# Layer 1 attention: stationary values and split transposed weights, 1/l applied with features on the partitions

## The edit

The transposed weights are kept as a high and a low part, both rounded: ScalarE copies the high part out of PSUM, VectorE subtracts for the low part. Two query blocks are taken together (PAIRS), and the values, [V high | V low | V high], are stationary: a product has 128 value columns stationary and up to 256 query columns moving, so the outputs stand with features on the partitions, high and low values' parts on two halves that GpSimd adds. 1/l is written to DRAM as a row and read back onto 64 partitions, and GpSimd multiplies by it. The outputs so need no transposes ahead of the projection. The transposes and values of a head are spread over the scores of the next. The copy of the keys' high part goes from ScalarE to GpSimd. The four small late loads share one semaphore.

```diff
 
-        PB, PT, NM, LS, RL, PBS = place(
-            8, ("PB", [P, 2, T], F32), ("PT", [P, 4, 512], F32), ("NM", [P, H1 * NT], F32),
-            ("LS", [P, H1 * NT], F32), ("RL", [P, H1 * NT], F32), ("PBS", [P, 2, T // 2], F32))
+        PB, LB, NM, LS, RL = place(8, ("PB", [P, 36 * P], F32), ("LB", [P, T], F32),
+                                   ("NM", [P, 2 * NT], F32), ("LS", [P, 2 * NT], F32), ("RL", [P, 2 * NT], F32))
+        PTH, PTL, KVS = place(
+            117, ("PTH", [P, 5, 512], F32R), ("PTL", [P, 5, 512], F32R), ("KVS", [P, NT, 3 * KVR], F32R))
+        LROW = nc.dram_tensor("l_rows", [2, T], F32)
...
+        ORDER = (7, 1, 6, 0, 5, 3, 4, 2)
+        S_SMALL, PT_BANKS, O_BANK = 4, (5, 6), 7
+        PAIRS = (3, 0, 2, 1)
+        PAIR_OF = (0, 0, 0, 0, 1, 2, 2, 2, 3, 3)
+        BANK_OF = (0, 1, 2, 3, 0, 0, 1, 2, 0, 1)
+        GROUPS = 10
+        DONE = (4, 5, 8, 10)
+        READY = (3, 4, 7, 8)
+        def past(eng, name, value):
+            if not (isinstance(value, int) and value <= 0):
+                eng.wait_ge(sem(name), value)
...
+        def group_parts(n):
+            j, b = PAIRS[PAIR_OF[n]], BANK_OF[n]
+            parts = [(k, t) for k in (2 * b, 2 * b + 1) for t in (2 * j, 2 * j + 1) if k <= t]
+            return [(k, t, i * P) for i, (k, t) in enumerate(parts)]
+        def group_width(n):
+            return len(group_parts(n)) * P
+        def a_transpose(pe, h, n):
+            pe.wait_ge(sem("a_p"), 8 * h + READY[PAIR_OF[n]])
+            past(pe, "a_pl", GROUPS * h + n - 1)
+            for k, t, c in group_parts(n):
+                last = nc.tensor.transpose(PS[:, PT_BANKS[n % 2], c:c + P], p_view(ORDER.index(t))[:, tile(k)], IDF[:, :])
+            last.then_inc(sem("a_t"), 1)
+        def a_values(pe, h, p, n):
+            pair = PAIR_OF[n]
+            j, b = PAIRS[pair], BANK_OF[n]
+            pe.wait_ge(sem("a_pl"), GROUPS * h + n + 1)
+            if b == 0:
+                past(pe, "a_oc", 8 * h + 2 * pair)
+            slot = n % 5
+            for k in (2 * b, 2 * b + 1):
+                final = k == 2 * j + 1
+                c, skip = 256 * (k % 2), P if final else 0
+                o = PS[:, O_BANK, skip:256]
+                v = KVS[:, k, p * KVR:p * KVR + 2 * KVR]
+                nc.tensor.matmul(o, v, PTH[:, slot, c:c + 256 - skip], start=(k == 0), stop=False)
+                last = nc.tensor.matmul(o, v, PTL[:, slot, c:c + 256 - skip], start=False, stop=final)
+            last.then_inc(sem("a_pv"), 1)
+        def pe_head_1(pe, h, p, early=False):
+            g, q = h - 1, 1 - p
+            a_scores(pe, h, p, 0)
+            if not early:
+                a_transpose(pe, g, 5)
+            a_scores(pe, h, p, 1)
+            if not early:
+                a_values(pe, g, q, 2)
+                a_values(pe, g, q, 3)
+                a_transpose(pe, g, 6)
+            a_scores(pe, h, p, 2)
+            if not early:
+                a_transpose(pe, g, 7)
+            a_scores(pe, h, p, 3)
+            if not early:
+                a_values(pe, g, q, 4)
+                a_transpose(pe, g, 8)
+            a_scores(pe, h, p, 4)
+            if not early:
+                a_transpose(pe, g, 9)
+                a_values(pe, g, q, 5)
+                a_values(pe, g, q, 6)
+                a_values(pe, g, q, 7)
+            a_transpose(pe, h, 0)
+            a_scores(pe, h, p, 5)
+            a_transpose(pe, h, 1)
+            if not early:
+                a_values(pe, g, q, 8)
+                a_values(pe, g, q, 9)
+            a_transpose(pe, h, 2)
+            a_scores(pe, h, p, 6)
+            a_transpose(pe, h, 3)
+            a_scores(pe, h, p, 7)
+            if early:
+                pe.wait_ge(sem("kv_hi"), 2)
+                pe.wait_ge(sem("kv_lo"), 1)
+            a_values(pe, h, p, 0)
+            a_values(pe, h, p, 1)
+            a_transpose(pe, h, 4)
...
+        def a_query_lo(pool, h, p, half):
+            cols = slice(512 * half, 512 * half + 512)
+            pool_wait(pool, "a_qh", h + 1)
+            last = nc.gpsimd.tensor_tensor(QL[:, p, cols], QT[:, bass.ds(h, 1), cols].rearrange("p o t -> p (o t)"),
+                                           f(QH[:, p, cols]), ALU.subtract)
+            if half:
+                last.then_inc(sem("a_qlo"), 1)
+                pool_wait(pool, "a_qlo", h + 1)
...
+        def a_exp(act, h, p, i):
+            act.wait_ge(sem("a_m"), 8 * h + i + 1)
+            past(act, "a_t", GROUPS * (h - 1) + DONE[pair_at(i)])
+            nc.scalar.activation(p_view(i), s_view(i), ACT.Exp, bias=stat(NM, p, i), accum_out=stat(LS, p, i))\
+                .then_inc(sem("a_p"), 1)
+        def a_turned_hi(act, h, p, n):
+            act.wait_ge(sem("a_t"), GROUPS * h + n + 1)
+            past(act, "a_pv", GROUPS * h + n - 4)
+            w = group_width(n)
+            nc.scalar.copy(PTH[:, n % 5, 0:w], PS[:, PT_BANKS[n % 2], 0:w]).then_inc(sem("a_ph"), 1)
+        def a_out(act, h, p, pair):
+            act.wait_ge(sem("a_pv"), GROUPS * h + DONE[pair])
+            past(act, "a_on", 2 * (h - 1) + 1 + pair // 2)
+            j = PAIRS[pair]
+            cols, o = slice(256 * j, 256 * j + 256), PS[:, O_BANK, 0:256]
+            nc.scalar.copy(QT[ring_rows(p), bass.ds(h - p, 1), cols].rearrange("p o t -> p (o t)"), o[ring_rows(p)])\
+                .then_inc(sem("a_oc"), 1)
+            nc.scalar.copy(OC[ring_rows(p), cols], o[ring_rows(1 - p)]).then_inc(sem("a_oc"), 1)
+        def act_head_1(act, h, p, early=False, final=False):
+            g, q = h - 1, 1 - p
+            if not early:
+                a_turned_hi(act, g, q, 4)
+                a_exp(act, g, q, 7)
+                a_turned_hi(act, g, q, 5)
+            a_exp(act, h, p, 0)
+            if not early:
+                a_turned_hi(act, g, q, 6)
+                a_out(act, g, q, 0)
+            a_exp(act, h, p, 1)
+            if not early:
+                a_turned_hi(act, g, q, 7)
+            a_exp(act, h, p, 2)
+            if not early:
+                a_turned_hi(act, g, q, 8)
+                a_out(act, g, q, 1)
+            a_exp(act, h, p, 3)
+            if not final:
+                a_query_hi(act, h + 1, q)
+            if not early:
+                a_turned_hi(act, g, q, 9)
+            a_exp(act, h, p, 4)
+            a_turned_hi(act, h, p, 0)
+            if not early:
+                a_out(act, g, q, 2)
+            a_turned_hi(act, h, p, 1)
+            a_exp(act, h, p, 5)
+            a_turned_hi(act, h, p, 2)
+            if not early:
+                a_out(act, g, q, 3)
+            a_turned_hi(act, h, p, 3)
+            a_exp(act, h, p, 6)
...
+        def a_max(dve, h, p, i):
+            dve.wait_ge(sem("a_s"), 8 * h + i + 1)
+            nc.vector.tensor_reduce(stat(NM, p, i), s_view(i), axis=AX.X, op=ALU.max, negate=True).then_inc(sem("a_m"), 1)
+        def a_weights(dve, h, p):
+            dve.wait_ge(sem("a_p"), 8 * h + 8)
+            past(dve, "a_lw", 16 * (h - 1))
+            cols = slice(p * NT, (p + 1) * NT)
+            nc.vector.reciprocal(RL[:, cols], LS[:, cols]).then_inc(sem("a_rl"), 1)
+        def a_turned_lo(dve, h, p, n):
+            dve.wait_ge(sem("a_ph"), GROUPS * h + n + 1)
+            slot, w = n % 5, group_width(n)
+            nc.vector.tensor_tensor(PTL[:, slot, 0:w], PS[:, PT_BANKS[n % 2], 0:w], f(PTH[:, slot, 0:w]), ALU.subtract)\
+                .then_inc(sem("a_pl"), 1)
+        def dve_head_1(dve, h, p, early=False):
+            g, q = h - 1, 1 - p
+            if not early:
+                a_turned_lo(dve, g, q, 4)
+            a_max(dve, h, p, 0)
+            if not early:
+                a_turned_lo(dve, g, q, 5)
+            a_max(dve, h, p, 1)
+            if not early:
+                a_turned_lo(dve, g, q, 6)
+            a_max(dve, h, p, 2)
+            if not early:
+                a_weights(dve, g, q)
+                a_turned_lo(dve, g, q, 7)
+            a_max(dve, h, p, 3)
+            if not early:
+                a_turned_lo(dve, g, q, 8)
+            a_max(dve, h, p, 4)
+            if not early:
+                a_turned_lo(dve, g, q, 9)
+            a_turned_lo(dve, h, p, 0)
+            a_max(dve, h, p, 5)
+            a_turned_lo(dve, h, p, 1)
+            a_turned_lo(dve, h, p, 2)
+            a_max(dve, h, p, 6)
+            a_turned_lo(dve, h, p, 3)
+            a_max(dve, h, p, 7)
...
+        def a_out_sum(pool, h, p, part):
+            pool_wait(pool, "a_oc", 8 * h + 4 + 4 * part)
+            rows = ring_rows(p)
+            js = slice(1, 3) if part else slice(0, 4, 3)
+            o = QT[rows, bass.ds(h - p, 1), :].rearrange("p o (j b t) -> p (o j) b t", j=4, b=2)[:, js]
+            c = OC[rows, :].rearrange("p (j b t) -> p j b t", j=4, b=2)[:, js]
+            l = LB[rows, :].rearrange("p (t j b) -> p j b t", j=4, b=2)[:, js]
+            nc.gpsimd.tensor_tensor(c, o, c, ALU.add).then_inc(sem("a_os"), 1)
+            if part == 0:
```

(166 more changed lines are left out.)

148 lines of the change are left out of this document (55 added, 93 removed).

## The computation

```python
q_latent, kv_latent = x @ wq_down, x @ wkv_down        # ranks 192 and 64
q = concat([q_latent @ wq_nope, rope(q_latent @ wq_rope)])
k = concat([kv_latent @ wk_nope, rope(kv_latent @ wk_rope)])
v = kv_latent @ wv_up
scores = einsum('bthd,bshd->bhts', q, k) / sqrt(192)
probs = softmax(where(causal, scores, min))
out = einsum('bhts,bshd->bthd', probs, v).reshape(b, t, -1) @ wo
```

## Baseline

| what | us |
|---|---|
| time, median of 3 runs (892.56 to 895.58) | 893.57 |
| the profiled execution's own time | 895.54 |
| its span, first to last instruction | 893.8 |
| TensorE busy in the span | 804.4 (90%) |
| VectorE, ScalarE, GpSimd busy | 622.3, 478.5, 333.6 |
| first score product of the attention starts | 483.5 |
| first and last value product start | 492.4, 798.8 |
| first product of the output projection | 804.17 |

### Its profile

One profiled execution on the slowest core, in us unless ns is written; L12 is line 12 of the kernel. 1 busy time (PEld: TensorE's weight loads), 2 busy tenths in 40 slices (PEclk: granted clock), 3 DMA queues, 4 the chain that ended last, 5 costly groups with the idle time before them and its releaser, 6 DMA issues.

```text
span 893.8 us, 17829 instructions
## 1 busy us (share of the span) xinstructions
PE 804.4 (90%) x5656; PEld 685.5 (77%) x5656; DVE 622.3 (70%) x1181; ACT 478.5 (54%) x976; POOL 333.6 (37%) x367
## 2 busy tenths in 40 slices
PE   2918888988789999998895999999999999989898
PEld 2615666666657999896684999999999999989787
DVE  5397999999659877755796555566556555646663
ACT  4437888888346566536277544454544445422350
POOL 5154565656243444223492332223233222230320
PEclk9967999999989999999998999999999999999999
DMA  3005000000067000000002000000000000000001
GB/s 129 1 0 236 2 0 0 0 0 1 1 186 202 1 0 0 0 1 0 1 1 107 1 2 0 0 0 0 0 0 0 0 0 0 1 1 1 1 1 48
DMA packets 5414, 20.68 MB, mean 23 GB/s; under 512 B 832, under 2 KB 3648, under 8 KB 4672
## 3 DMA queue, kind: packets, MB, share of 16 engines
q1 hardware_dynamic: 5376, 20.18, 7.0%
HBM read 19.13 MB, written 1.05 MB: 23 GB/s over the span
## 4 chain that ended last, share of the span: by engine, by line
PE 74%; DVE 13%; ACT 5%; issue 5%; POOL 2%; DMA 1%; DVEq 0%; ACTq 0%; SPq 0%; POOLq 0%
PE PS L840 14%; PE PS L147 8%; PE PS L148 7%; PE PS L149 7%; PE PS L829 7%; PE PS L813 5%; PE PS L818 5%; PE PS L814 4%; PE PS L294 3%; DVE AL L371 2%; PE PS L298 2%; PE PS L557 2%; PE PS L299 2%; PE PS L260 1%; ACT AT L346 1%
## 5 line engine op out<-in xcount | busy, mean ns | idle before, releaser
L913 DVE TENSOR_REDUCE NM<-PS 128x128 f32 (+10 forms) x128 | 96.9, 758 | 89.4 <-PE PS L818 87.8
L840 PE MATMUL PS<-KV,PT 128*128 128x64 f32 x1152 | 142.8, 269 | 0.3 <-DVE QT L920 0.3
L840 PEld LDWEIGHTS PS<-KV,PT 128*128 128x128 f32 x1152 | 138.7, 192 | 0.5 <-DVE QT L920 0.5
L900 ACT ACTIVATE PB<-PS,NM 128x1024 f32<-128x1024 f32 (+1 forms) x64 | 61.1, 955 | 102.7 <-DVE NM L913 102.7
L888 POOL TENSOR_TENSOR QL<-QT,QH 128x1024 fp32r<-128x1024 f32 x15 | 35.4, 2362 | 158.9 <-ACT QH L878 158.9
L346 ACT ACTIVATE AT<-PS 128x512 f32<-128x512 f32 (+1 forms) x160 | 86.2, 589 | 12.8 <-PE PS L260 12.7
L813 PE MATMUL PS<-KH,QH 128*128 128x384 f32 (+1 forms) x192 | 75.8, 395 | 7.9 <-DVE KL L1490 6.8
L851 DVE COPY PT<-PS 128x512 f32<-128x512 f32 (+3 forms) x128 | 74.6, 583 | 3.2 <-PE PS L829 2.6
L818 PE MATMUL PS<-KH,QL 128*128 128x384 f32 (+1 forms) x192 | 76.1, 396 | 0.0
L371 DVE TENSOR_TENSOR AL<-AT,AH 128x512 fp32r<-128x512 f32 (+1 forms) x80 | 72.3, 905 | 3.4 <-POOL AH L362 2.0
L345 ACT ACTIVATE AH<-PS 128x512 fp32r<-128x512 f32 (+1 forms) x112 | 65.2, 582 | 16.7 <-PE PS L260 16.7
(11 more groups left out here) (286 smaller groups left out, 2164.0 us busy)
## 6 DMA issues: line engine op xcount, KB each, us to landing
WO<-in_wo SPq DMA_DIRECT2D x1, 3072.0 KB, 28.4
UP<-in_up SPq DMA_DIRECT2D x1, 2560.0 KB, 9.1
DOWN<-in_down SPq DMA_DIRECT2D x1, 2560.0 KB, 14.8
WQN<-in_wqn SPq DMA_DIRECT2D x1, 1536.0 KB, 6.8
WV<-in_wv SPq DMA_DIRECT2D x1, 1536.0 KB, 15.2
GU<-in_gu SPq DMA_DIRECT2D x1, 1536.0 KB, 7.4
X<-in_x SPq DMA_DIRECT2D x2, 512.0 KB, 4.1
WRN<-in_wqr SPq DMA_DIRECT2D x1, 1024.0 KB, 30.2
```

Of the source, the lines that this page charges most:

```text
L840: last = nc.tensor.matmul(PS[:, O_BANK, 0:KVR], PT[:, n % 4, tile(sb % 4)], KV[:, sb, :], start=(sb == 0), stop=(sb == tt))
L900: nc.scalar.activation(p_view(i), s_view(i), ACT.Exp, bias=NM[:, col], accum_out=LS[:, col])\
L913: nc.vector.tensor_reduce(NM[:, bass.ds(8 * h + ORDER[i], 1)], s_view(i), axis=AX.X, op=ALU.max, negate=True)\
```

## A guess before measuring

TensorE was taken to bound layer-1 attention, at about 19.2 us a head, falling to about 17 with waits. 893.6 less 35 (heads) and 5 (end) gave about 853 us; it predicted 852, range 832 to 874.

## Measured

New time over old: 0.9689, so faster.

| | before | after |
|---|---|---|
| time, median of four runs, us | 894.07 (892.56 to 895.58) | 866.21 (865.85 to 866.65) |
| ratio to before, 95% interval | | 0.9689 (0.9671 to 0.9706) |
| span of the profiled execution, us | 893.8 | 864.9 |
| TensorE, VectorE, ScalarE, GpSimd busy, us | 804.4, 622.3, 478.5, 333.6 | 752.6, 620.4, 564.1, 437.1 |

What follows compares the result with a forecast made beforehand.

Steps and rivals of the forecast that it cites:

- 893.6 - 35 - 5: Whole kernel: 893.6 us before, less 35 us in the heads and 5 us at the end, about 853 us.
- the heads' saving: Layer-1 attention heads: 2.2 us saved on each of some 16 heads, 35 us.
- Removes 8.9 us of value products a head: TensorE in layer-1 attention: the old value products go, 142.8 us over 16 heads, 8.9 us a head.
- New products cost 0.12 us each, 4.7 us a head: TensorE: 40 rounded products a head of 256 columns (eight of 128), priced from the output projection, about 4.7 us.
- About 17 us a head, 2.2 us saved, because of waits: Heads: TensorE's work falls to roughly 15 us, but waits on the low part's way make it about 17.
- the 19.2 assumed: Layer-1 attention before the change: a head takes about 19.2 us, with TensorE busy throughout.
- Where the waits come from: Heads: the low part waits in turn on TensorE, ScalarE and VectorE; about 17 us a head, not 15.
- The two transposition banks: Heads: with only two such banks for the low part's path, waits were expected: about 17 us a head, not 15.
- ScalarE 15 to 17 us a head, VectorE about even: Heads: ScalarE's exponentials, weight copies and output copies total 15 to 17 us; VectorE swaps copies for ten subtractions, nearly even.
- The end gains 7 us and gives back 2: After the heads: eight times eight transposes go, 7 us; a longer way from last values to projection costs about 2.

## Afterwards

### Why the prediction was right, and where its sum was off

It said 852 us, 832 to 874, by way of faster heads (its sum, 893.6 - 35 - 5, gives 853.6); measured were 866.2, ratio 0.9689 (0.9671 to 0.9706). The main cause is the one it gave: TensorE bounds the heads, and the value products became cheaper. Before, TensorE was busy for all 80.00 us from 600 to 680. A head held 36 value products of 64 plain float32 columns, 72 records in the trace, 7.4 us by their starts; now it holds 40 of up to 256 rounded columns at about 0.12 us, 4.7 us. The score products stayed at 8.1 us, the transposes with the waits that fall behind them rose from 4.0 to 4.9, and the head fell from 19.44 to 17.69 us. With these 40 products issued twice and nothing else changed, a head took 22.03 us and the kernel 936.8: of 4.7 us of added TensorE work a head, 4.34 were paid. That kernel's values cost 2.1 us a head more than those before the change, and its heads are 2.6 us longer than before; what else the change does costs a head an estimated 0.5 us. What the change saves is the products.

That the heads' saving came near, 28.9 us where 35 were forecast, is in part luck: the prediction put the products' saving 1.5 us a head too high and the waits 1.1 us too high, and the two errors nearly cancel. Step by step:

- "Removes 8.9 us of value products a head": mis-sized. It took the group's busy time, 142.8 us over 16 heads, and busy time also counts the tail of each run of overlapping products. Starts give 7.4 us, so 2.7 us were saved a head where the sum had 4.2. The Trainium skill's page "Trainium Kernel Development and Optimization", section Performance Expectations, says that matmul busy time is a bad metric for how close a kernel is to roofline, because matmuls are pipelined; for the price of one group this trace shows the same, with 142.8 us by busy time against 16 x 7.4 = 118 us by starts.
- "New products cost 0.12 us each, 4.7 us a head": right, 4.7 us by starts. The eight of 128 columns are hardly cheaper than the others.
- "About 17 us a head, 2.2 us saved, because of waits": the waits came, 0.9 us a head where the sum implied 2 (17 against 15), and the head is 17.69 us, 1.75 us shorter. It started from 19.44 us and not from the 19.2 assumed, which divides the stretch from the first to the last value product by 16.
- Where the waits come from: TensorE stands behind ScalarE's exponentials and output copies and VectorE's subtractions, as the prediction had it in kind. The two transposition banks, which it named, show little by themselves: the transposes stood idle behind VectorE's subtractions for 2.2 us in the whole kernel. A third bank wasn't tried. It isn't one wait. With one exponential put ahead of the output copies that wait went, the head was 0.18 us shorter, and the kernel stayed at 865.5 us; with output copies put ahead of the transposed weights it was 868.2; with half of the output copies moved from ScalarE to VectorE, ScalarE was busy for 59.6 instead of 67.5 us of 80 and the kernel took 884.0, since values then waited for VectorE. With the low part's products left out TensorE lost 2.35 us of products a head and the head only 1.15 (849.2 us). What sets this last floor, near 16.5 us a head with ScalarE 89% busy, stays open: the runs show that it is no single order or copy that was tried.
- "ScalarE 15 to 17 us a head, VectorE about even": right, 14.9 us (67.48 of 80 us, of a head of 17.69) and 11.5 against 11.9 us (26.00 and 24.50 of 40 us).
- "The end gains 7 us and gives back 2": this step failed. From the last block's scores on, the kernel is 1.3 us slower. The last value product comes 3.1 us later than before: nothing covers the way of each group through TensorE, ScalarE and VectorE there, and TensorE waits 0.55, 0.47, 1.04 and 0.94 us (0.42 and 0.32 before). Then GpSimd waited 4.76 us for 1/l to come back from DRAM, so that the projection starts 1.4 us later behind the last value product, though 16 transposes of 3.4 us are gone from that way. Behind its start 48 transposes went, 4.7 us by starts, but only 3.2 us came back: after 6.42 us without a matmul the granted clock was 0.50, and the first 18 products started 0.21 us apart until 782.4 us, 1.8 us more than at 0.12. With the reciprocal taken about 5 us earlier, the gap before the projection shrank to 3.48 us in the trace; the kernel took 864.8 us (861.8 to 866.6), a gain that the runs alone don't separate from none.

### What to carry to other kernels

Price a TensorE change by the starts of consecutive products in the timeline, up to the start of what follows them, not by a group's busy time. Work taken from the bounding engine is returned only down to where the waits behind the next engines begin; doubling it and halving it in two runs shows on which side of that point a kernel stands. Where several short waits share a period, moving the owner of one in its queue moved most of the wait and hardly the period, in both orders of ScalarE's queue that were run, and a stage that was hidden inside a loop is paid in full behind the loop's last pass.

### What the runs showed of the hardware

- Plain float32 products cost more than their columns say. The kernel before has 576 value products of 64 columns, and the trace holds 1152 records of them, 0.107 us from start to start: 0.21 us a product. A rounded product of 256 columns took 0.12 us; products of 128 columns started 0.11 us apart where one followed another. With a 128x128 stationary operand for each, records of 64, 128 and 256 moving columns so start 0.107 to 0.12 us apart in runs of their own kind, and the change gains by having 40 of them a head in place of 72. The page "FP8 and Floating Point Precision" of the Trainium skill, section TensorE Precision Notes, gives true float32 four passes through the array; by that, 64 columns would cost what 256 rounded columns do, an estimated 0.12 us. The trace shows more, 0.21 us in two records, and the measurement decides; whether it is passes or loads of weights, no run here tells.
- VectorE and GpSimd slowed each other. VectorE's subtraction of two SBUF operands of 1024 columns took 1.23 us alone; of the two at 777.10 the first took 1.23 and the second 2.55 us, while GpSimd multiplied, which took 2.31 us instead of 1.51 to 1.67. The page "GPSIMD Engine Reference" of the Trainium skill, section Specifications, says that GpSimd shares its SBUF interfaces with VectorE, with contention when a VectorE instruction has two SBUF inputs; the trace agrees with that. Loads of weights ran at the same time, at 225 GB/s, but such a slowing needs none: in layer 0 after the change, where the profile shows 0 GB/s from 88 to 200 us, VectorE's subtraction of 384 columns took 0.56 us alone and 1.27 us beside GpSimd's.

```profile
98.24 1.27 POOL L360 TENSOR_TENSOR AL<-AT,AH 128x512 fp32r<-128x512 f32 x1 [1.50 <-ACT AT L350]
98.66 1.27 DVE L375 TENSOR_TENSOR AL<-AT,AH 128x384 fp32r<-128x384 f32 x1
...
102.98 0.56 DVE L375 TENSOR_TENSOR AL<-AT,AH 128x384 fp32r<-128x384 f32 x1
```

- The granted clock fell to 0.50 also in the kernel before, in a gap of only 1.74 us without a matmul, where it met transposes (16 in 3.4 us); after the change it met products of the projection, of which those from 778.8 to 782.4 us came at 0.21 us.
